# Entmax threshold in three evaluations instead of four, with its arithmetic on VectorE

### What does this kernel compute?

```python
x = x + attention0(layernorm(x), ...)       # differential causal attention, 8 heads
x = x + ffn0(layernorm(x), ...)             # silu(gate) * up, hidden width 1024
x = x + retrieval(layernorm(x), ...)        # below; the change is here
x = x + ffn1(layernorm(x), ...)             # weights = lut[idx], hidden width 688

def entmax15(x):
    x = (x - max(x)) / 2
    xs = sort_descending(x); rho = arange(1, n + 1)
    mean, meansq = cumsum(xs) / rho, cumsum(xs * xs) / rho
    tau = mean - sqrt(clip((1 - rho * (meansq - mean**2)) / rho, 0))
    tau_star = tau[sum(tau <= xs) - 1]
    return clip(x - tau_star, 0) ** 2

# retrieval: 8 heads of 128, a memory of 256 rows, 3 steps
xi = layernorm(hidden) @ Wq.T               # per head
for _ in range(3):
    scores = (xi @ K.T) * beta              # rows x 256, per head
    w = entmax15(scores)
    xi = w @ V
out = xi @ Wo.T
```

### What does the change do?

- One evaluation less for each tile and step: `EVALS` 3, and relus of evaluation 1, 2 and the last on 8, 8 and 6 heads by ScalarE (before 8, 8, 8 and 6).
- The start bound is formed from the running means of the eight largest instead of from the values themselves: a multiply and a scan more, on VectorE.
- The second evaluation moves the threshold by a formula with the fall of the mean since the first, for which the statistics have two buffers.
- All small arithmetic is on VectorE, in 10, 11 and 8 operations, counting two of `dve_rate`, behind one semaphore; GpSimd has none of it.
- Sixteen small constants more are set on GpSimd at the start, and the order lists of all engines are new.

```diff
-EVALS = 4
+EVALS = 3
 TOP = 8
 
 HEAD_GROUPS = ((range(0, RH),),) * QT
-ACT_HEADS = (0, 8, 8, 8, 6)
+ACT_HEADS = (0, 8, 8, 6)
+CURVATURE = 0.85
+LEAST_MOVE = 1e-20
 
 
 
...
@@ -229,6 +231,8 @@
         pool.memset(g.eps[:, :], LN_EPS).then_inc(self.consts, 1)
         for n in range(TOP):
             pool.memset(g.top_roots[:, n:n + 1], (n + 1) ** -0.5).then_inc(self.consts, 1)
+            pool.memset(g.top_share[:, n:n + 1], 1 / (n + 1)).then_inc(self.consts, 1)
+            pool.memset(g.top_decay[:, :, n:n + 1], n / (n + 1)).then_inc(self.consts, 1)
         pool.memset(self.unit_q[:, :, :, :], 0.0).then_inc(g.filled, 1)
         pool.memset(g.V[:, :, :, HD:], 1.0).then_inc(g.filled, 1)
         g.lut.zero(pool, g.filled)
...
+    SOLVED = (("rmean", "mean_sq", "s2", "excess", "den", "rden", "step", "nt", "scaled", "rmove"),
+              ("rmean", "mean_sq", "s2", "ratio", "fall", "excess", "bend", "den", "rden", "step", "nt"),
+              ("rmean", "mean_sq", "s2", "excess", "den", "rden", "step", "nt"))
+
...
-        dve.wait_ge(self.top_step, 5 * quad + 4)
-        dve.tensor_tensor(self.bound[:, heads, :], self.g.top_roots[:, :].unsqueeze(1).to_broadcast([P, 4, TOP]),
-                          self.top[:, heads, :], ALU.subtract).then_inc(self.top_step, 1)
-        dve.wait_ge(self.top_step, 5 * quad + 5)
-        dve.tensor_reduce(self.vec["start"][:, heads], self.bound[:, heads, :], AX.X, ALU.min).then_inc(self.start_ready, 1)
+        each = lambda a: a[:, :].unsqueeze(1).to_broadcast([P, 4, TOP])
+        flat = lambda a: a.rearrange("p h n -> p (h n)")
+        dve.wait_ge(self.top_step, 7 * quad + 4)
+        dve.tensor_tensor(self.top[:, heads, :], self.top[:, heads, :], each(self.g.top_share), ALU.mult).then_inc(self.top_step, 1)
+        dve.wait_ge(self.top_step, 7 * quad + 5)
+        dve.tensor_tensor_scan(flat(self.running[:, heads, :]), flat(self.g.top_decay[:, :, :]), flat(self.top[:, heads, :]),
+                               0.0, ALU.mult, ALU.add)\
+           .then_inc(self.top_step, 1)
+        dve.wait_ge(self.top_step, 7 * quad + 6)
+        dve.tensor_tensor(self.running[:, heads, :], each(self.g.top_roots), self.running[:, heads, :], ALU.subtract).then_inc(self.top_step, 1)
+        dve.wait_ge(self.top_step, 7 * quad + 7)
+        dve.tensor_reduce(self.vec["start"][:, heads], self.running[:, heads, :], AX.X, ALU.min).then_inc(self.start_ready, 1)
 
...
@@ -1086,48 +1107,63 @@
         if h + 1 == self.act_heads(k):
             self.await_relu(dve, s, k, h)
         self.await_relu(dve, s, k, h + 1)
-        dve.bn_stats(self.stats[:, h:h + 2, :].rearrange("p a b -> p (a b)"),
+        dve.bn_stats(self.stats[k % 2][:, h:h + 2, :].rearrange("p a b -> p (a b)"),
                      over[:, h:h + 2, :].rearrange("p a b -> p b a")).then_inc(self.stats_ready, 1)
 
     def dve_sums(self, dve, s, k):
 
-        e, v = s * EVALS + k, {n: x[:, :] for n, x in self.vec.items()}
-        mean, deviations = self.stats[:, :, 1], self.stats[:, :, 2]
-        dve.wait_ge(self.stats_ready, (e + 1) * self.PAIRS)
-        dve.tensor_tensor(v["mean_sq"], mean, mean, ALU.mult).then_inc(self.sums_step, 1)
-        dve.wait_ge(self.sums_step, 2 * e + 1)
-        if e:
-            dve.wait_ge(self.num_step, 2 * e)
-        dve.scalar_tensor_tensor(v["s2"], v["mean_sq"], float(MEM), deviations, ALU.mult, ALU.add).then_inc(self.s2_ready, 1)
+        v, mean, deviations = {n: x[:, :] for n, x in self.vec.items()}, self.stats[k % 2][:, :, 1], self.stats[k % 2][:, :, 2]
+        dve.wait_ge(self.stats_ready, (s * EVALS + k + 1) * self.PAIRS)
+        dve.reciprocal(v["rmean"], mean).then_inc(self.solved, 1)
+        dve.tensor_tensor(v["mean_sq"], mean, mean, ALU.mult).then_inc(self.solved, 1)
+        self.await_solved(dve, s, k, "mean_sq")
+        dve.scalar_tensor_tensor(v["s2"], v["mean_sq"], float(MEM), deviations, ALU.mult, ALU.add).then_inc(self.solved, 1)
+        if k == 1:
+            dve.tensor_tensor(v["ratio"], self.stats[0][:, :, 1], v["rmean"], ALU.mult).then_inc(self.solved, 1)
+
+    def dve_excess(self, dve, s, k):
+
+        v = {n: x[:, :] for n, x in self.vec.items()}
+        if k == 1:
+            self.await_solved(dve, s, k, "ratio")
+            dve.scalar_tensor_tensor(v["fall"], v["ratio"], -1.0, v["rmove"], ALU.add, ALU.mult).then_inc(self.solved, 1)
+        else:
+            self.await_solved(dve, s, k, "s2")
+        dve.scalar_tensor_tensor(v["excess"], v["s2"], -1.0, v["rmean"], ALU.add, ALU.mult).then_inc(self.solved, 1)
+        if k == 1:
+            self.await_solved(dve, s, k, "excess")
+            dve.tensor_tensor(v["bend"], v["excess"], v["fall"], ALU.mult).then_inc(self.solved, 1)
+        else:
+            dve.tensor_scalar(v["den"], v["s2"], 3.0, None, ALU.add).then_inc(self.solved, 1)
 
     def dve_denominator(self, dve, s, k):
 
-        e, v = s * EVALS + k, {n: x[:, :] for n, x in self.vec.items()}
-        dve.wait_ge(self.s2_ready, e + 1)
-        dve.scalar_tensor_tensor(v["den"], v["s2"], 3.0, self.stats[:, :, 1], ALU.add, ALU.mult).then_inc(self.sums_step, 1)
-        dve.wait_ge(self.sums_step, 2 * e + 2)
-        if e:
-            dve.wait_ge(self.nt_ready, e)
-        dve.reciprocal(v["rden"], v["den"]).then_inc(self.rden_ready, 1)
-
-    def pool_numerator(self, pool, s, k):
-
-        e, v = s * EVALS + k, {n: x[:, :] for n, x in self.vec.items()}
-        pool.wait_ge(self.s2_ready, e + 1)
-        pool.tensor_tensor(v["s2_sq"], v["s2"], v["s2"], ALU.mult).then_inc(self.num_step, 1)
-        pool.wait_ge(self.num_step, 2 * e + 1)
-        pool.tensor_scalar(v["num"], v["s2_sq"], -1.0 / MEM, 1.0 / MEM, ALU.mult, ALU.add).then_inc(self.num_step, 1)
-
-    def pool_move(self, pool, s, k):
-        e, v = s * EVALS + k, {n: x[:, :] for n, x in self.vec.items()}
-        pool.wait_ge(self.num_step, 2 * e + 2)
-        pool.wait_ge(self.rden_ready, e + 1)
+        v = {n: x[:, :] for n, x in self.vec.items()}
+        if k == 1:
+            self.await_solved(dve, s, k, "bend")
+            dve.tensor_scalar(v["den"], v["bend"], -1.0, 2.0, ALU.max, ALU.add).then_inc(self.solved, 1)
+        self.await_solved(dve, s, k, "den")
+        dve.reciprocal(v["rden"], v["den"]).then_inc(self.solved, 1)
+
+    def dve_move(self, dve, s, k):
+
+        v = {n: x[:, :] for n, x in self.vec.items()}
+        offset, share = (0.5, -0.5 / MEM) if k == 1 else (-0.5, 2.0 / MEM)
+        self.await_solved(dve, s, k, "rden")
+        dve.scalar_tensor_tensor(v["step"], v["rden"], offset, v["excess"], ALU.add, ALU.mult).then_inc(self.solved, 1)
+        self.await_solved(dve, s, k, "step")
         if k == 0:
-            pool.tensor_tensor(v["nt"], v["num"], v["rden"], ALU.mult).then_inc(self.nt_ready, 1)
-            return
-        pool.tensor_tensor(v["move"], v["num"], v["rden"], ALU.mult).then_inc(self.move_ready, 1)
-        pool.wait_ge(self.move_ready, s * (EVALS - 1) + k)
-        pool.tensor_tensor(v["nt"], v["nt"], v["move"], ALU.add).then_inc(self.nt_ready, 1)
+            dve.tensor_scalar(v["nt"], v["step"], share, None, ALU.mult).then_inc(self.solved, 1)
+        else:
+            dve.scalar_tensor_tensor(v["nt"], v["step"], share, v["nt"], ALU.mult, ALU.add).then_inc(self.solved, 1)
+
+    def dve_rate(self, dve, s):
+
+        v = {n: x[:, :] for n, x in self.vec.items()}
+        self.await_solved(dve, s, 0, "nt")
+        dve.tensor_scalar(v["scaled"], v["nt"], -LEAST_MOVE, MEM / CURVATURE, ALU.min, ALU.mult).then_inc(self.solved, 1)
+        self.await_solved(dve, s, 0, "scaled")
+        dve.reciprocal(v["rmove"], v["scaled"]).then_inc(self.solved, 1)
 
...
@@ -1152,20 +1188,19 @@
 
 INTERLEAVED = {
     "pe":
-        "p*16 a p*2 a*4 p a p*2 a*4 p*2 a p*2 a p a p a p*2 a*5 x0 a*2 x0 a x0*2 a x0*4 a*2 x0 a*2 x0 a*2 r0 a r0*2 a r0 a r0*2 "
-        "x1*10 r1*6 r0*10 r1*10 r0*10 r1*10 r0*6 x0*2 r1*6 x0 x1*2 x0*2 x1 x0*4 x1*6",
+        "p*16 a p*2 a*4 p*2 a*3 p a*2 p*3 a p*3 a p a p a*3 x0 a*5 x0 a*2 x0 a*7 x0 a x0 a x0*3 x1 x0 x1*5 x0 x1*3 r0*3 x1 r0*2 r1 r0 "
+        "r1*5 r0*10 r1*10 r0*10 r1*10 r0*6 x0*2 r1*5 x0 r1 x0 x1*2 x0*2 x1 x0*3 x1*6",
     "act":
-        "p*22 a*2 p*2 a*2 l*4 p*2 a p a*2 p*2 l*2 a l*2 p*2 a p*2 a l*2 a l*2 x0 a*2 x0*2 l*2 x0 l*2 x0 a*2 l*4 a x0 a r0 a r0 "
-        "l r0*2 l x1 r0*2 l*2 x1*2 r0*3 x1*2 r0*5 x1 r0*4 r1*2 r0*7 r1*4 r0 l*2 r0 r1*2 r0 r1 r0 r1 l*2 r0*2 r1*4 r0*4 r1*4 "
-        "r0*4 r1*5 r0 r1*2 r0*3 r1*2 r0*2 r1 r0 r1*3 r0*4 r1*4 r0*2 r1*4 r0 r1*4 r0*3 r1*5 r0 r1*2 r0*3 r1*2 r0*2 r1*4 r0*2 "
-        "r1*4 r0*4 r1*4 r0*5 r1*2 r0*2 r1*2 r0*2 r1*9 x0*4 x1*4",
+        "p*22 a*2 p*2 a*2 p*2 l*2 a l*2 p a*2 p*3 a p*2 l p a l*2 a l x0 a*3 x0 a l*4 a*3 x0 a l*2 x0 l x0 l x1*3 l x1 l*2 x1 l x0 "
+        "r0*2 x1 r0*2 r1 r0*2 r1 l r0*4 r1 l*3 r0*4 r1*3 r0*5 r1*3 r0*2 r1 r0*2 r1*4 r0*2 r1*3 r0*2 r1*4 r0*4 r1*2 r0*4 r1*4 r0*5 r1*2 "
```

(43 more changed lines are left out.)

### What does the profiler show before the change?

How to read it: one execution, slowest core, us unless ns; L and a number is a source line. 1 busy time by engine, 2 the same in 40 slices (tenths; PEclk the granted TensorE clock), 3 DMA queues, 4 the chain that set the end, 5 groups by cost and what they waited for, 6 DMA issues and landing times.

```text
span 268.0 us, 4194 instructions; the slowest of 8 cores (260.9 to 268.0 us)
## 1 busy us (share of the span) xinstructions
PE 196.6 (73%) x1422; PEld 163.7 (61%) x1422; DVE 193.7 (72%) x511; ACT 182.8 (68%) x380; POOL 67.0 (25%) x172
## 2 busy tenths in 40 slices
PE   7764989999999997958893008867329401999996
PEld 7543877665887695948681008756129301999884
DVE  1486674888589699977989998797896899530311
ACT  2242468886965837856799996887798889972210
POOL 7211735042340505222201525111110022120100
PEclk9999799999999998897999555999757955699999
DMA  6458989100000000000000000000000000000000
GB/s 190 125 167 304 273 244 321 32 2 0 2 2 0 1 2 0 2 0 0 1 1 0 0 0 2 0 0 4 1 0 0 0 0 1 2 1 0 2 20 20
DMA packets 9061, 11.57 MB, mean 43 GB/s; under 512 B 1824, under 2 KB 7504, under 8 KB 9040
## 3 DMA queue, kind: packets, MB, share of 16 engines
q1 hardware_dynamic: 7504, 10.45, 12.5%
q10 hardware_dynamic: 1536, 0.86, 1.2%
HBM read 11.04 MB, written 0.26 MB: 42 GB/s over the span
## 4 chain that ended last, share of the span: by engine, by line
PE 37%; DVE 27%; ACT 17%; DMA 6%; POOL 5%; issue 4%; SPq 2%; DVEq 0%
DVE r_stats L1089 10%; ACT r_over L1070 10%; PE banks L827 8%; DMA lut<-in_lut 6%; PE banks L1019 5%; PE banks L1035 4%; PE banks L1139 3%; PE banks L293 3%; DVE r_top L1044 3%; DVE lut_leaf L585 3%; PE banks L920 3%; ACT lut_leaf L565 3%; PE banks L850 2%; PE banks L680 2%; DVE idx L585 2%
## 5 line engine op out<-in xcount | busy, mean ns | idle before, releaser
L1070 ACT ACTIVATE r_over<-r_scores,r_nt 128x256 f32<-128x256 f32 x180 | 75.0, 508 | 16.1 <-POOL r_nt L1130 14.5
L1089 DVE BATCH_NORM_STATS2 r_stats<-r_over 128x6 f32<-128x512 f32 x72 | 46.9, 689 | 10.6 <-ACT r_over L1070 9.4
L1139 PE MATMUL banks<-ident,r_over 128*128 128x128 f32 x96 | 17.5, 349 | 42.7 <-ACT r_over L1070 40.7
L1139 PEld LDWEIGHTS banks<-ident,r_over 128*128 128x128 f32 x96 | 14.8, 180 | 45.6 <-issue 42.8
L1035 PE MATMUL banks<-r_K,r_xi 128*128 128x256 f32 x96 | 24.3, 398 | 8.8 <-ACT r_scores L1060 4.8
L1117 POOL TENSOR_TENSOR r_s_sq<-r_s 128x8 f32<-128x8 f32 x24 | 4.8, 198 | 94.4 <-DVE r_s L1101 94.4
L1035 PEld LDWEIGHTS banks<-r_K,r_xi 128*128 128x128 f32 x96 | 17.9, 195 | 13.1 <-issue 5.9
L1019 PE MATMUL banks<-r_scores,r_V 128*128 128x128 f32 x192 | 25.4, 295 | 0.4 <-ACT r_scores L1145 0.4
L1019 PEld LDWEIGHTS banks<-r_scores,r_V 128*128 128x128 f32 x192 | 24.8, 212 | 0.9 <-ACT r_scores L1145 0.7
L565 ACT ACTIVATE lut_leaf<-lut_bit,lut,lut_delta 128x536 f32<-128x536 int32 x28 | 21.8, 839 | 1.2 <-DVE lut_bit L546 1.1
L585 DVE COPY_PREDICATED lut_leaf<-lut_bit,lut_leaf 128x536 f32<-128x536 int32 x32 | 22.4, 756 | 0.0
(11 more groups left out here) (139 smaller groups left out, 383.7 us busy)
## 6 DMA issues: line engine op xcount, KB each, us to landing
x_ctx<-in_x_ctx SPq DMA_DIRECT2D x4, 256.0 KB, 9.6
w_gate<-in_w_gate SPq DMA_DIRECT2D x1, 1024.0 KB, 10.0
w_up<-in_w_up SPq DMA_DIRECT2D x1, 1024.0 KB, 12.9
w_down<-in_w_down SPq DMA_DIRECT2D x1, 1024.0 KB, 19.2
r_wq<-in_Wq SPq DMA_DIRECT2D x1, 1024.0 KB, 10.1
r_wo<-in_Wo SPq DMA_DIRECT2D x1, 1024.0 KB, 10.2
idx<-in_gate_idx SPq DMA_DIRECT2D x1, 688.0 KB, 12.6
idx<-in_up_idx SPq DMA_DIRECT2D x1, 688.0 KB, 21.0
```

The source lines that it names most:

```text
L1070: act.activation(self.over[:, h, :], self.S[:, h, :], ACT.Relu, bias=self.vec["nt"][:, h:h + 1]).then_inc(self.act_relu, 1)
L1089: dve.bn_stats(self.stats[:, h:h + 2, :].rearrange("p a b -> p (a b)"), over[:, h:h + 2, :].rearrange("p a b -> p b a")).then_inc(self.sta ...
L1139: last = pe.transpose(self.ps[:, self.bank(*use), (h % 2 * MC + c) * P:(h % 2 * MC + c + 1) * P], self.over[:, h, c * P:(c + 1) * P], self ...
```

### How fast was the old version?

| | before |
|---|---|
| time, median of 3 runs | 267.89 us (266.9 to 269.93) |
| profiled execution, span of the slowest core | 268.0 us (cores 260.9 to 268.0) |
| TensorE busy | 196.6 us (73%) |
| VectorE busy | 193.7 us (72%) |
| ScalarE busy | 182.8 us (68%) |
| GpSimd busy | 67.0 us (25%) |
| shares of the chain that ended last | TensorE 37%, VectorE 27%, ScalarE 17%, DMA 6%, GpSimd 5% |

### Faster or slower?

The kernel now needs 3.5% less time.

The changed kernel takes 261.7 us at the median of six executions, against 268.4 us for the kernel before. In three of the changed kernel's six and in one of the other's the chip was in a slower state that adds time whatever the kernel; the remaining ones took 258.0 to 261.3 us against 266.9 to 269.9 us, a ratio of 0.965 (95% interval 0.960 to 0.970), which is 3.5% or about 9 us less. In the profiled execution core 5 took 260.3 us at a mean granted TensorE clock of 0.869 of full speed, the others 253.5 to 256.6 us at 0.887 to 0.911.

The account below looks back on a forecast made before the run. ScalarE and VectorE were taken as nearly equally loaded in the retrieval, VectorE then setting the pace. Half of some 3 us latency saved per tile-step, over four or so, left 6 us: 262 us, range 255 to 269.

Parts of the forecast that it names:

- ScalarE relieved of about 20 us: In the retrieval, ScalarE loses 48 of its 180 relus, 0.41 us each: about 20 us less, not itself the gain.
- the gain that was put down to latency: In the retrieval, less waiting per tile-step, not less engine work, was to give 6 us.
- some 3 us less of latency per tile-step: Three rounds of relus replace four; an evaluation goes from 5.5 to about 6 us, a tile-step loses some 3 us.
- the half: Half of the 3 us per tile-step was counted as lost to collisions on VectorE, busy for 109 of 122 us.
- the four tile-steps: The gain was counted over the four or so tile-steps that follow one another without cover, leaving 6 us.
- VectorE about 6 us heavier: In the retrieval, VectorE saves 15 us of statistics but gains 16 us of small operations and 5 for the bound.
- 78 more small operations: VectorE's small operations rise from 96 to 174; dependent ones start 0.20 us apart, so they cost 16 us.
- 5 for the bound: The multiply and running means ahead of the bound, 24 more operations on VectorE, cost 5 us.
- its own 15 us for the statistics: VectorE loses 24 of its 72 statistics over relus, 0.61 us each: 15 us less.
- the prediction's 109 us of VectorE: VectorE's busy time where the tiles take turns in the retrieval, near 109 us after the change, from 102.9 of 122.4.
- VectorE becomes the engine that sets the pace: In the retrieval, VectorE ends near 109 us busy and sets the pace, while ScalarE falls to about 86 us.
- The other side that was named: VectorE's extra 6 us come on top as tiles collide there: about 273 us; slower was given a chance of 0.14.

### Why was the prediction right in its time and wrong in its sum?

**The time.** The prediction was 262 us, 6 us faster than before, with a range of 255 to 269. Measured were 261.7 us at the median of all executions, and 3.5% or 9 us less than the kernel before where the ratio is taken (0.960 to 0.970). Time and direction held. The sum behind them did not: it gave nothing to the two largest terms, some 17 us saved and 12 us lost, which largely cancelled. That the time fell so near was luck.

**The main cause is the new order lists, which the prediction gave no term.** The prediction's text doesn't speak of the order at all. With everything of the change but its order lists, the kernel took 275.6 us, 2.9% slower than before (ratio 1.023 to 1.036). With them it is 3.5% faster: with three evaluations they are worth 0.064 of the time before, some 17 us, more than the whole gain. With the old formula and bound the same exchange of lists moved the ratio from 0.986 to 0.922 (263.2 and 248.5 us, on two chips), again 0.064. The traces show three things that the lists do. They bring tile 1's first feed-forward ahead of the retrieval: from 90 to 115 us TensorE is busy for 24.8 us instead of 21.5 (22.1 with the old lists and the new arithmetic; means of the cores, as what follows). They keep the tiles half a step apart, so that one evaluates while the other is on TensorE; VectorE's unoccupied time in the retrieval (from the first search for the eight largest to the last statistics) is 5.7 us, against 18.9 with the old lists and the same arithmetic. And tile 1's last relus no longer stand behind copies of tile 0: from the last statistics to the last relus it takes 3.9 us instead of 10.6. The third is 6.7 of the 15.1 us that the mean core gains; how the first two share the rest wasn't measured. The TensorE clock is no rival: in core 1's retrieval the mean granted was 0.78 of full speed before, 0.78 after and 0.76 with the old lists (between its levels of 1.2 and 2.4 GHz, so a mean of both), and TensorE was busy for 64 of the changed kernel's 114 us.

**ScalarE relieved of about 20 us: right in size.** Its busy time fell from 182.7 to 164.8 us in the mean of the cores. The prediction also said that this would not be the gain. No run took work from ScalarE alone; 18 us less of it together with 19 us less on VectorE gave 4.4 us with the old lists.

**One evaluation less: the gain that was put down to latency.** The prediction saw some 3 us less of latency per tile-step (one tile's passage through one of the three steps; four rounds of 5.5 us against three of 6 would be 4) and kept half of it, over four tile-steps, for 6 us. The evaluation struck alone, on the old order and with the arithmetic still on GpSimd, gave 263.8 us, 1.7% less, 4.4 us. It freed 19 us of VectorE and 18 us of ScalarE. The larger part was lost again, since in the old lists, made for four evaluations, ready relus stood behind work that was not, and the tiles ended their steps together: 5.7 us more unoccupied time of VectorE in the retrieval, the longest of its waits there now for TensorE's scores (9.5 us on core 1, before 0.2), and 7.0 us more wait for the last relus. So 6 us wasn't far off for this part alone, but it was given for the whole change, and no run tests the 3 us, the half or the four tile-steps by themselves.

**The new formula and bound: no term in the time.** The prediction put them into VectorE's load and, as half a microsecond per evaluation (5.5 to 6 us), into the latency. The load itself it let pass as waiting that would be filled. Together they cost 0.043 of the time before, 11.6 us, with either order.

**VectorE about 6 us heavier: mis-sized, and with the wrong sign.** It ended 3.9 us lighter, 193.6 to 189.7 us. The prediction charged 0.20 us for each of 78 more small operations, 16 us, and 5 for the bound. The bound was right: without the running means VectorE was busy for 5.2 us less. With its own 15 us for the statistics, the 78 operations then come to about 6 us, an estimate, and not 16. 0.20 us is the usual distance between operations that wait for each other. An operation that needs nothing of the one before starts 0.08 to 0.12 us after it, as the one that forms the denominator does in the changed kernel (155.75 behind 155.67 us on core 1), and such an operation also fits between two that depend on each other. Moving the old formula's 66 operations to VectorE cost it 6.2 us, or 0.09 each. The Trainium skill, VectorE: DVE Perf Modes, section "The DRAIN you can't avoid", says that the next operation does not start until the pipeline has emptied, that one which is not held starts earlier, and that in its chain of eight copies a semaphore after each cost nothing extra. The trace agrees that neighbours without a wait overlap; for these small operations the wait does cost, 0.20 against 0.08 to 0.12 us. That the prediction's 109 us of VectorE lie near the 108.2 measured in the retrieval is no hit either: it started from 102.9 us in a window of 122.4, where the whole retrieval had 116.5 in 133.5.

**VectorE becomes the engine that sets the pace: right, and shown.** In the changed kernel it is busy for 95% of the retrieval and waits for no engine there. Taking the running means away (5.2 us of its work) shortened that stretch by 4.7 us and the kernel to 255.4 us (ratio 0.952 against 0.965).

**The other side that was named: near in size, not in its reason.** The prediction also named a slower outcome: VectorE's 6 us more would come on top, because the tiles collide and each small chain delays the other tile's relus; then about 273 us. The change on the old lists, at 275.6 us, comes near. Part of the reason is borne out: against the same kernel with the old formula and bound, 11.5 us more work of VectorE made the retrieval 12.3 us longer. But against the kernel before VectorE was not heavier (192.4 against 193.6 us), and the retrieval was as long (133.2 against 133.5 us). The mean core took 6.3 us longer, and the wait from the last statistics to the last relus alone grew by 6.5 us, from 4.1 to 10.6. That the new lists would prevent it, the prediction had no step for.

**The move from GpSimd to VectorE is neutral.** The prediction gave it no price apart from the load and the latency. With three evaluations and the old formula it was 263.8 us on GpSimd and 263.2 on VectorE in the old order, and 250.3 and 248.5 in the new one, both within the intervals.

**The account.** One evaluation less 4.4 us saved, the move to VectorE 0.8 lost (not to be told from nothing), the new formula and running means 11.6 lost, the order 17.3 saved: together 9.3 us saved, of some 268. The first and the last belong together: 7.0 us of wait for the last relus were opened by striking the evaluation from the old lists, and about as much is given back by the new ones. What the new order would give with four evaluations wasn't tried, so how much of the 17 us needs the missing evaluation stays open.

### What carries over to other kernels?

When a change takes work away from two interleaved streams, the fixed order of each engine has to be made anew; without that, 19 us less work on VectorE and 18 us less on ScalarE gave 4 us here, and with more arithmetic it became a loss. Price an order list as a term of its own: look in the trace at which phase each stream is in when the other is on TensorE, and for ready work that stands behind a wait in the same engine's list. And for small operations count by whether they depend on their neighbour, not by one distance for all.

### What did the runs show of the hardware?

- On VectorE, most small operations of 128x8 that wait for the one before start 0.20 us apart, which is 0.03 to 0.04 us after its end (0.15 us behind one of 0.12, 0.24 behind a reciprocal of 0.20). Those with no such wait start 0.08 to 0.12 us apart, with durations of 0.12 to 0.20 us. To the start of VectorE's next instruction the old formula's eight operations take 1.20 us, its four before 0.73. The Trainium skill, Perfetto Trace Analysis, section "Optimizing Scalar/DVE Operations", says that the profiled latency of an instruction is about twice the time for which it keeps the engine, as the second half overlaps with the next; the trace agrees for neighbours that don't wait (0.17 us long, 0.08 us apart).
- The scan over 128x32 for the running means took 224 ns in eleven of twelve cases and 710 ns in one (core 1); its mean of 265 ns is the duration of none. The multiply of the same size ahead of it took 192.
- On GpSimd an operation of 128x8 takes 0.20 us as a rule, but in the kernel before the addition that writes the new threshold took 2.56 us once (at 163.69 us on core 6), while VectorE ran four predicated copies of 128x536 (163.52 to 166.22 us).
